# Chunk order, bias spread, first layer norm's statistics and the last chunk of Wv Wo in an adjacency and graph-attention kernel

**Profiler page.** One profiled execution on the slowest core, in us unless ns is written; L12 is line 12 of the kernel. 1 busy time (PEld: TensorE's weight loads), 2 busy tenths in 40 slices (PEclk: granted clock), 3 DMA queues, 4 the chain that ended last, 5 costly groups with the idle time before them and its releaser, 6 DMA issues.

```text
span 132.9 us, 1688 instructions; the slowest of 8 cores (131.7 to 132.9 us)
## 1 busy us (share of the span) xinstructions
PE 124.2 (93%) x588; PEld 100.0 (75%) x588; DVE 85.2 (64%) x228; ACT 55.6 (42%) x99; POOL 33.9 (26%) x55
## 2 busy tenths in 40 slices
PE   6879999999999999999999999999999999999910
PEld 6524754788888888888898888888888888889900
DVE  0085697999994052674545385237567899989680
ACT  3007008999112922362163421334435444538700
POOL 2000044369997000040072000000004430035330
PEclk9999999999999999999999999999999999999996
DMA  4999999810000000000300000000000000000584
GB/s 114 189 294 270 340 242 311 260 37 0 2 0 0 0 5 0 0 1 2 72 7 5 0 0 0 0 0 0 0 0 2 5 2 0 0 0 0 189 280 168
DMA packets 5465, 9.29 MB, mean 70 GB/s; under 512 B 848, under 2 KB 1104, under 8 KB 5456
## 3 DMA queue, kind: packets, MB, share of 16 engines
q1 hardware_dynamic: 5456, 9.18, 23.7%
HBM read 7.08 MB, written 2.10 MB: 69 GB/s over the span
## 4 chain that ended last, share of the span: by engine, by line
PE 88%; DMA 5%; DVE 2%; SPq 1%; POOLq 0%; POOL 0%; issue 0%
PE bank L843 55%; PE bank L856 8%; PE bank L916 6%; PE bank L862 6%; DMA aff<-w_o_t 5%; PE bank L917 4%; PE bank L939 4%; PE bank L909 2%; PE bank L896 1%; PE bank L890 1%; DVE last_stats L677 1%; SPq L242 1%; DVE mixed L672 1%; POOLq L43 0%; POOL last_rstd L357 0%; DVE mixed L833 0%
## 5 line engine op out<-in xcount | busy, mean ns | idle before, releaser
L856 PE MATMUL bank<-aff,y 128*128 128x512 f32 x32 | 14.7, 601 | 1.5 <-DMA aff<-w_o_t 1.5
L523 DVE SCALAR_TENSOR_TENSOR zg_t<-zg_t,bank 128x512 fp32r<-128x512 f32 x8 | 5.4, 686 | 14.8 <-ACT zg_t L388 14.8
L303 POOL TENSOR_TENSOR r_l<-guarded,minus_half 128x4 f32<-128x4 f32 x2 | 2.0, 1018 | 43.3 <-DVE guarded L605 43.3
L856 PEld LDWEIGHTS bank<-aff,y 128*128 128x128 f32 x32 | 5.8, 190 | 8.4 <-issue 5.7
L520 DVE TENSOR_TENSOR v_lo<-bank,v_hi 128x512 fp32r<-128x512 f32 (+1 forms) x9 | 5.7, 629 | 8.0 <-ACT v_hi L364 8.0
L388 ACT ACTIVATE zl_t<-bank 128x512 fp32r<-128x512 f32 x8 | 4.8, 596 | 13.2 <-PE bank L843 13.2
L364 ACT ACTIVATE v_hi<-bank 128x512 fp32r<-128x512 f32 (+1 forms) x9 | 4.9, 547 | 11.8 <-PE bank L843 11.7
L292 POOL TENSOR_SCALAR ln_veps<-ln_mv 128x2 f32<-128x2 f32 (+2 forms) x6 | 1.6, 275 | 29.7 <-DVE ln_mv L534 29.5
L388 ACT ACTIVATE zg_t<-bank 128x512 fp32r<-128x512 f32 x8 | 4.6, 592 | 10.9 <-PE bank L843 10.9
L523 DVE SCALAR_TENSOR_TENSOR zl_t<-zl_t,bank 128x512 fp32r<-128x512 f32 x8 | 5.3, 684 | 5.0 <-ACT zl_t L388 4.9
L369 ACT ACTIVATE h<-mixed,ln_nmr,ln_rstd 128x512 f32<-128x512 f32 x6 | 4.5, 805 | 8.8 <-POOL ln_nmr L297 8.8
(11 more groups left out here) (157 smaller groups left out, 356.1 us busy)
## 6 DMA issues: line engine op xcount, KB each, us to landing
y<-w_v SPq DMA_DIRECT2D x4, 256.0 KB, 6.4
aff<-w_o_t SPq DMA_DIRECT2D x4, 256.0 KB, 8.2
x_raw<-x SPq DMA_DIRECT2D x4, 256.0 KB, 7.4
h<-w_lang_t SPq DMA_DIRECT2D x2, 512.0 KB, 13.7
x_raw<-w_grav_t SPq DMA_DIRECT2D x2, 512.0 KB, 12.7
out<-y SPq DMA_DIRECT2D x1, 1024.0 KB, 5.1
out<-mixed SPq DMA_DIRECT2D x4, 256.0 KB, 3.6
k_nm<-x SPq DMA_DIRECT2D x1, 512.0 KB, 11.9
```

The source lines that it names most:

```text
L523: return nc.vector.scalar_tensor_tensor(dst, hi_part.bitcast(F32), -2.0, double, ALU.mult, ALU.add)
L856: last = nc.tensor.matmul(bank[WVO[c]][:], wv_raw[:, v, P * c:P * c + P], wo_raw[:, v], start=(v == 0), stop=(v == C - 1))
```

**Timings so far.**

| what | value |
|---|---|
| time, median of 3 runs | 135.71 us (135.0 to 136.17) |
| profiled execution, its own time | 134.66 us |
| profiled execution, span of the slowest core | 132.9 us (cores: 131.7 to 132.9) |
| TensorE matmul busy | 124.2 us (93%), 588 instructions |
| TensorE weight load busy | 100.0 us (75%), overlaps the matmuls |
| VectorE busy | 85.2 us (64%) |
| ScalarE busy | 55.6 us (42%) |
| GpSimd busy | 33.9 us (26%) |
| granted TensorE clock, by core | 0.985 to 0.997 |
| chain of waits: TensorE, DMA, VectorE | 88%, 5%, 2% |

**Reference program.**

```python
def _layernorm(x, axis=-1, eps=1e-05):
    m = jnp.mean(x, axis=axis, keepdims=True)
    v = jnp.var(x, axis=axis, keepdims=True)
    return (x - m) / jnp.sqrt(v + eps)

def _L0_gnn_ref(x, support, kernel, bias):          # called with adj for both
    W = support * kernel
    return jnp.einsum('bnf,nm->bmf', x, W) + bias

def _L1_gnn_ref(h, causal_mask, W_lang, W_grav, W_V, W_O, gate_logit, log_sigma):
    z_l = jnp.einsum('bnd,ed->bne', h, W_lang)
    z_g = jnp.einsum('bnd,ed->bne', h, W_grav)
    v = jnp.einsum('bnd,ed->bne', h, W_V)
    ...
    K = w_l * K_l + (1.0 - w_l) * K_g               # from cosines of z_l, distances of z_g
    out = jnp.einsum('bnm,bmd->bnd', K, v)
    return jnp.einsum('bnd,ed->bne', out, W_O)

x = _layernorm(x + _L0_gnn_ref(x, adj, adj, L0_gnn_bias))
x = _layernorm(x + _L1_gnn_ref(x, adj, ...))
# x is (32, 256, 512) f32, adj (256, 256), bias (512,), the W are (512, 512)
```

**Modification.** The second chunk of Wv and Wo is loaded ahead of adj. The bias is no longer loaded broadcast to 128 partitions by SyncE's queue (256 KB behind x): ScalarE's queue loads it as one row of 2 KB, TensorE multiplies it by a row of ones into a bank, and ScalarE copies the bank. The first pair's first layer norm drops `bn_stats`/`bn_aggr`: VectorE's sum with the bias also accumulates the row's total, a small operation makes the negative mean, ScalarE squares with that as bias and accumulates, and GpSimd makes the factors; three tiles of the output are then written by VectorE and one by ScalarE (two and two before). Chunk 3 of Wv Wo is split into `hi` and `lo` on ScalarE and VectorE and multiplied in three fp32r passes in place of one f32 product. The order of ScalarE's and VectorE's work around it changes.

```diff
+        w3_s = [[z[:, 0].rearrange("p b s n -> p (b s n)")[:, D * part:D * part + D] for part in range(2)] for z in (zl_t, zg_t)]
...
             load_wvo(0)
+            load_wvo(1)
             sp.dma_start(mask[:], adj.rearrange("(j p) m -> p j m", p=P)).then_inc(adj_loaded, 16)
-            load_wvo(1)
             for t in range(T):
                 sp.dma_start(x_raw[:, t], x_pairs[0][:, t]).then_inc(x0_loaded[t], 16)
-            sp.dma_start(bias_b[:], bias.broadcast_to([P, D])).then_inc(bias_loaded, 16)
             for v in range(2, C):
                 load_wvo(v)
...
+            def first_factors(b):
+
+                ns = tiles_of(b)
+                pool.wait_ge(first_squared, J * b + J)
+                nc.gpsimd.tensor_scalar(first["veps"][:, ns], first["squares"][:, ns], 1.0 / D, LN_EPS, ALU.mult,
+                                        ALU.add).then_inc(first_veps_made, 1)
+                pool.wait_ge(first_veps_made, b + 1)
+                nc.gpsimd.tensor_tensor(first["rstd"][:, ns], first["veps"][:, ns], minus_half[:, 0:J],
+                                        ALU.pow).then_inc(first_rstd_made, 1)
+                pool.wait_ge(first_rstd_made, b + 1)
+                pool.wait_ge(first_nmean_made, J * b + J)
+                nc.gpsimd.tensor_tensor(first["nmr"][:, ns], first["nmean"][:, ns], first["rstd"][:, ns],
+                                        ALU.mult).then_inc(first_nmr_made, 1)
...
-            norm_factors(0, 0, 0, 2)
-            norm_factors(0, 1, 2, T)
+            for b in range(PAIR):
+                first_factors(b)
             x1_lo(3)
...
+            def first_square(t):
+                act.wait_ge(first_nmean_made, t + 1)
+                nc.scalar.activation(h[0][:, t], mixed[:, t], ACT.Square, bias=first["nmean"][:, t:t + 1],
+                                     accum_out=first["squares"][:, t:t + 1]).then_inc(first_squared, 1)
+
+            def first_normalize(t):
+                act.wait_ge(first_nmr_made, t // J + 1)
+                nc.scalar.activation(h[0][:, t], mixed[:, t], ACT.Identity, bias=first["nmr"][:, t:t + 1],
+                                     scale=first["rstd"][:, t:t + 1]).then_inc(h0_ready[t], 1)
...
+            act.dma_start(bias_row, bias).then_inc(bias_loaded, 16)
+            act.wait_ge(bias_ready, 1)
+            nc.scalar.copy(bias_b[:], bank[BIAS][:]).then_inc(bias_out, 1)
             for t in range(T):
                 act.wait_ge(x0_loaded[t], 16)
                 hi(x_s[0][:, t], x_raw[:, t]).then_inc(x0_hi, 1)
+            for t in range(T):
+                first_square(t)
+            act.wait_ge(wvo_loaded[C - 1], 32)
+            hi(w3_s[0][0], wv_raw[:, C - 1]).then_inc(w3_hi, 1)
+            hi(w3_s[1][0], wo_raw[:, C - 1]).then_inc(w3_hi, 1)
+            first_normalize(0)
             act.wait_ge(mix_ready, T)
-            normalize(0, 1, 0, 0, h[0], mixed).then_inc(h0_ready[0], 1)
             x1_hi_of(0)
             x1_hi_of(1)
+            save_wvo(0)
+            save_wvo(1)
             x1_hi_of(2)
-            normalize(0, 2, 0, 2, h[0], mixed).then_inc(h0_ready[2], 1)
+            save_wvo(2)
+            save_wvo(3)
+            ht_hi_of(0, 0)
             x1_hi_of(3)
-            for c in range(C):
-                save_wvo(c)
-            ht_his(0)
+            for c in range(1, C):
+                ht_hi_of(0, c)
...
+            def first_mix_sum(t):
+                dve.wait_ge(mix_ready, t + 1)
+                nc.vector.scalar_tensor_tensor(mixed[:, t], bank[MIX[0][t]][:], 1.0, bias_b[:], ALU.mult, ALU.add,
+                                               accum_out=first["total"][:, t:t + 1]).then_inc(mix_out, 1)
+
+            def first_mean(t):
+                dve.wait_ge(mix_out, t + 1)
+                nc.vector.tensor_scalar(first["nmean"][:, t:t + 1], first["total"][:, t:t + 1], -1.0 / D, None,
+                                        ALU.mult).then_inc(first_nmean_made, 1)
...
+            def h0_of(t):
+                dve.wait_ge(first_rstd_made, t // J + 1)
+                nc.vector.tensor_scalar(h[0][:, t], mixed[:, t], first["nmean"][:, t:t + 1], first["rstd"][:, t:t + 1],
+                                        ALU.add, ALU.mult).then_inc(h0_ready[t], 1)
...
-            dve.wait_ge(bias_loaded, 16)
-            mix_outs(0, 0)
-            mix_outs(0, 1)
-            h0_of(1, 1)
+            dve.wait_ge(bias_out, 1)
+            for t in range(T):
+                first_mix_sum(t)
+                first_mean(t)
+            h0_of(1)
+            dve.wait_ge(w3_hi, 1)
+            lo(w3_s[0][1], wv_raw[:, C - 1], w3_s[0][0]).then_inc(w3_split, 1)
+            dve.wait_ge(w3_hi, 2)
+            lo(w3_s[1][1], wo_raw[:, C - 1], w3_s[1][0]).then_inc(w3_split, 1)
+            h0_of(2)
+            h0_of(3)
             x1_lo(0)
             x1_lo(1)
-            h0_of(3, 2)
-            x1_lo(2)
             wl_hi_of(0)
             wl_hi_of(1)
             wl_lo_of(0)
             wl_lo_of(1)
+            x1_lo(2)
+            ht_lo(0, 0)
             wl_hi_of(2)
             wl_hi_of(3)
-            for c in range(C):
+            for c in range(1, C):
                 ht_lo(0, c)
-            mix_outs(1, 0)
-            mix_outs(1, 1)
+            for b in range(PAIR):
+                mix_outs(b)
...
-                last = nc.tensor.matmul(bank[WVO[c]][:], wv_raw[:, v, P * c:P * c + P], wo_raw[:, v], start=(v == 0), stop=(v == C - 1))
-                if v == C - 1:
-                    last.then_inc(wvo_ready, 1)
+                nc.tensor.matmul(bank[WVO[c]][:], wv_raw[:, v, P * c:P * c + P], wo_raw[:, v], start=(v == 0), stop=False)
+
+            def wvo_last_chunk():
+
+                pe.wait_ge(w3_hi, 2)
+                for c in range(C):
+                    nc.tensor.matmul(bank[WVO[c]][:], w3_s[0][0][:, P * c:P * c + P], w3_s[1][0], start=False, stop=False)
+                pe.wait_ge(w3_split, 1)
+                for c in range(C):
+                    nc.tensor.matmul(bank[WVO[c]][:], w3_s[0][1][:, P * c:P * c + P], w3_s[1][0], start=False, stop=False)
+                pe.wait_ge(w3_split, 2)
+                for c in range(C):
+                    nc.tensor.matmul(bank[WVO[c]][:], w3_s[0][0][:, P * c:P * c + P], w3_s[1][1], start=False,
+                                     stop=True).then_inc(wvo_ready, 1)
...
             warm_up()
+            pe.wait_ge(bias_loaded, 16)
+            nc.tensor.matmul(bank[BIAS][:], ones[0:1, :], bias_row, start=True, stop=True).then_inc(bias_ready, 1)
             for c in range(C):
                 wvo_chunk(0, c)
             for c in range(C):
@@ -975,13 +1049,14 @@
                     pe.wait_ge(mix_lo_top, 1)
                     nc.tensor.matmul(bank[LO_SUM][:, 0:J], ones[:], mix_lo_max[:], start=True, stop=True).then_inc(mix_lo_summed, 1)
                 wvo_chunk(1, c)
+            pe.wait_ge(bias_out, 1)
             pe.wait_ge(mix_lo_known, 1)
             mix_has_lo = pe.value_load(mix_lo_sum[0:1, 0:1].bitcast(I32))
             for b in range(PAIR):
                 mix_batch(0, b, x0_hi, x0_split)
-            for v in range(2, C):
-                for c in range(C):
-                    wvo_chunk(v, c)
+            for c in range(C):
+                wvo_chunk(2, c)
+            wvo_last_chunk()
             pe.wait_ge(mix_out, T)
             for t in range(T):
                 transpose_h0(t)
```

More of the change, by code:

```diff
@@ L93, in bass_adj_resnorm_kernel, with norm_buffers @@
         d2_scale = scal[:, 7:8]
-        def norm_buffers(name):
-            return {n: sb(f"{name}_{n}", [P, G * T] + s) for n, s in (("stats", [6]), ("mv", [2]), ("veps", []), ("nmean", []),
+        def norm_buffers(name, tiles):
+            return {n: sb(f"{name}_{n}", [P, tiles] + s) for n, s in (("stats", [6]), ("mv", [2]), ("veps", []), ("nmean", []),
                                                                       ("rstd", []), ("nmr", []))}
@@ L102, in bass_adj_resnorm_kernel @@
         last_stats = sb("last_stats", [P, J, 2, 6])
-        ln = [norm_buffers("ln1"), norm_buffers("ln2")]
+        ln = [norm_buffers("ln1", T), norm_buffers("ln2", G * T)]
+        first = {n: sb(f"first_{n}", [P, T]) for n in ("total", "nmean", "squares", "veps", "rstd", "nmr")}
         wl_raw, wv_raw = h[1], y0
@@ L112, in bass_adj_resnorm_kernel @@
         wvo_raw = y0
+        bias_row = row_r[0:1, :]
+        w3_s = [[z[:, 0].rearrange("p b s n -> p (b s n)")[:, D * part:D * part + D] for part in range(2)] for z in (zl_t, zg_t)]
         row_mask = [mix_w, bias_b[:].rearrange("p (j n) -> p j n", j=J)]
@@ L121, in bass_adj_resnorm_kernel @@
         HT = ((0, 1, 2, 3), (4, 5, 2, 3))
-        WVO, LO_SUM = (4, 5, 6, 7), 3
+        WVO, LO_SUM, BIAS = (4, 5, 6, 7), 3, 1
         ZL, ZG = ((0, 1, 2, 3), (0, 1, 6, 7)), ((4, 5, 6, 7), (2, 3, 4, 5))
@@ L136, in bass_adj_resnorm_kernel @@
         bias_loaded = sem("bias_loaded")
+        bias_ready = sem("bias_ready")
```

(52 more changed lines are left out.)

**Predicted.** TensorE was taken to bound the kernel: chunk 3's passes give 0.7 us less, the idle moved by the late adj 0.6 us more. The sum is 0.1 us less, 135.6 us, range 134.1 to 137.0 us.

**Effect.** Run time went up by 1.7%.

The changed kernel takes 137.54 us (median of 4 runs, 137.38 to 137.84) against 135.75 us before on the same chip (135.0 to 136.17): ratio 1.0168, 95% interval 1.0119 to 1.0218. It is 1.8 us slower. In the experiments further down many cores were granted only 0.82 of the full clock from about 10 us on, whichever kernel ran, and an execution with such cores takes 151 to 154 us. The profiled execution took 137.38 us with a span of 135.7 us on its slowest core, core 2.

A forecast was written before the change was run, and what follows sets the result against it.

The forecast's parts named there:

- the 10.6 us counted on: When TensorE would reach the middle of chunk 1, where it needs adj's preparation; it would leave only at 12.1 us.
- The bias product takes about 0.85 us: On TensorE ahead of chunk 0: the bias product takes about 0.85 us, mostly fitting into 0.62 us of idle.
- Adj was to land at 9.0 us: Adj lands at 9.0 instead of 7.1 us; TensorE's idle moves from before chunk 1 into its middle, plus 0.6 us.
- Chunk 3 in twelve passes: On TensorE, chunk 3 of Wv Wo takes 2.75 us for 3.45 us, so 0.7 us less.
- The splits and the new statistics: The w3 splits on ScalarE and VectorE and the statistics run beside chunk 2, done near 22 us.
- The strongest way to the other side: Adj lands at 9.6 us or later; VectorE's splits hold second mix and first projection another microsecond: 137.3 us; slower's chance 0.17.

**Why the prediction was wrong.**

The forecast was no change, 135.6 us with 134.1 to 137.0 us; measured were 137.54 us. The main cause of the miss is that the one-row bias product, put right behind the warm-up products, left TensorE at half rate on five of eight cores. On the slowest core the bias product and the first twelve Wv Wo instructions took until 14.65 us, instead of the 10.6 us counted on. There the small product LO_SUM, which the mix waits for, came 3.2 us later than on the slowest core before (11.45 us); behind it 0.4 us were gained, and the spans of the two profiled executions differ by the 2.8 us that are left (135.7 against 132.9 us). The runs that show the cause: with the same product over all 128 rows, or with the bias loaded by DMA, none of 40 traced cores came to full rate later than 7.3 us, while with the one-row product 10 of 16 did so at 9.5 to 12.6 us. With adj still second the median core span was then 133.5 us, against 135.5 to 135.9 us for the cores that changed rate at 12.1 to 12.6 us.

- "The bias product takes about 0.85 us and mostly fits into the 0.62 us of idle ahead of chunk 0." This step failed. Its length was taken from full rate; it took 1.06 to 2.0 us. Its effect on the clock was left out altogether: on the slowest core the f32 instructions cost twice their time until 12.45 us. LO_SUM came there at 14.65 us, where adj would have allowed it at 12.1 us: 2.5 us. The kernel before runs at half rate in the warm-ups too:

```profile
1.11 3.35 PE L851 MATMUL bank<-ones 128*128 128x128 f32 x14 [1.11 <-DVE ones L691]
```

Their starts are 0.21 us apart; the transposes of 128 columns at full rate are 0.11 us apart. On the core that the forecast read, full rate came at 4.4 us, ahead of chunk 0, and the forecast took the rise for settled by then. On two other cores of the same execution it came at 6.4 and 6.7 us.

- Adj was to land at 9.0 us, and the idle to move from ahead of chunk 1 to the middle of it, for 0.6 us more. The mechanism was right: on the cores at full rate TensorE waited 1.3 to 1.8 us there. The size was too small. adj's preparation started at 9.50 us in the mean, and the sum compared with one core of the kernel before, on which LO_SUM came at 11.45 us, later than the mean of 11.06 us. On the cores at full rate LO_SUM came at 12.45 to 12.69 us, about 1.5 us behind that mean. Putting adj first again shortened the span of cores at full rate early to 132.1 to 132.3 us, against 133.8 to 134.1 us, but left the whole kernel at 137.65 us: the slow cores never waited for adj.
- Chunk 3 in twelve passes was to give 0.7 us. Right in direction, too large. Chunks 2 and 3 together took 6.45 us against 6.87 us, 0.4 us less. The passes run at 0.23 us each as counted, but the first waits for ScalarE. From the start of the last f32 instruction to that of the second pass it takes 0.93 us, where one of each kind needs 0.66 us (0.43 and 0.23 us): 0.27 us lost. The change of number format is not the reason, as the same change between chunk 1 and the mix, where nothing is waited for, takes 0.66 us.
- The splits and the new statistics were to run beside chunk 2 and to be done when it ends. Nearly so: ScalarE rounds the second weight until 23.8 us (`23.18 0.61 ACT L391 ACTIVATE zg_t<-aff 128x512 fp32r<-128x512 f32 x1`), 0.1 us past the end of chunk 2, and the passes begin at 23.85 us; this is the 0.27 us above. At the lowered clock, with TensorE slower and ScalarE not, the same stretch takes 0.79 us, no more than one of each kind needs there (0.53 and 0.26 us). With the order of loads and the bias put back, the kernel was 1.1 us faster than before at that clock (151.34 against 152.47 us) and even with it on cores at full clock (132.1 against 132.2 us).
- The strongest way to the other side was given as 137.3 us, near the measured time, but with another mechanism: VectorE holding the second mix and the first projection. The trace has no such gap; between LO_SUM and the first projection the slowest core gained 0.4 us. That the number is near is luck.

The two causes don't add up: on each core the later of the two sets LO_SUM. Half rate alone costs about 3 us: with adj first and the one-row product, cores that changed rate at 12.1 to 12.6 us took 135.5 to 135.9 us; with adj first and all 128 rows, 28 cores took 131.6 to 133.1 us. The late adj alone costs 0.9 to 1.9 us on a core at full rate (133.5 against 132.6 us with the product over all rows, 134.0 against 132.1 us with the one-row product), and nothing on a core at half rate. So neither mend alone brought the whole time back: 137.65 us with adj first, 137.12 us in the one execution with all rows in which no core was at the lowered clock. With both it was 134.6 us, in one execution, where the kernel before took 134.3 to 135.85 us.

By the Trainium skill, "TensorE: Matmul & The Clock Gate", section "Part 1: The HAM clock gate (the "warmup" mystery)", the lower clock is the default and activity of the engine releases the full one. The trace agrees that TensorE starts at half rate and rises only after it has worked, but here having no idle time isn't enough: core 2 had none from 1.1 us on and stayed at half rate until 12.45 us. The same page of the Trainium skill, under "Seeing it yourself", warns that on trn2 clock events in traces have been observed to be unreliable and should be cross-checked. Here the events agree with the lengths of the instructions; what misleads is the mean clock ahead of the first event, which reads 1.00 in stretches where one f32 instruction of 512 columns takes 0.85 us.

What stays open: whether the count of rows in the weights or in the moving data is what matters (the product over 128 rows changed both, with zeros in 127 of the moving rows), why six of 16 cores with the one-row product came to full rate early all the same, and why one untraced core took 135.4 us with the product over all rows.

**What to carry to other kernels.**

A small product with few rows is not free when it stands right behind the warm-up: here it held TensorE at half rate for up to 8 us on some cores, and the slowest of eight cores sets the time. Giving it all rows, zeros included, was enough here; putting it where the clock is already up was not tried. When two loads change places, reckon for each core what waits on the later one, and read the rate of the first products from their lengths, not from the clock row. Where two causes overlap on the slowest core, mending one alone may not show in the whole time.

**What the runs showed of the hardware.**

- A two-instruction f32 product with one row, following 14 warm-up instructions without a gap, left TensorE at half rate until 9.5 to 12.6 us on 10 of 16 traced cores. With 128 rows, 127 of them zeros in the moving data, it was 0 of 24 (by 7.3 us at the latest). Without the product it was 0 of 24 as well (by 7.3 us).
- With the bias loaded broadcast and adj second, three of eight traced cores fell to half rate again (granted clock 0.50 from 12.8 to 16 us on the core shown) behind a wait for adj of 1.58 to 2.00 us; four instructions then took 3.46 us in place of 1.96 us. A wait of 2.71 us on another core of the same execution had no such effect, nor had waits of up to 2.08 us on 16 cores with the product over 128 rows, so the length of the wait alone doesn't decide it.
- An fp32r product following an f32 one loses nothing by the change of format: 0.66 us from the last f32 start to the second fp32r start at full rate, the sum of one of each (0.43 and 0.23 us).
